# The last shared expert unit behind the routed tiles, with two-batch gather buffers beside it

### What is the reference?

```python
x = x + tanh(g_xattn) * ssm(ctx, layernorm(x))      # scan over 512 steps, 4 batches
x = x + attention(rms(x, w_ln1))                    # 16 heads, causal
h = rms(x, w_ln2).reshape(4 * 512, 512)
probs = softmax(h @ w_router)
top_w, top_i = top_k(probs, 2)                      # 2 of 8 experts per token
combine = sum(one_hot(top_i, 8) * top_w, axis=1)
y = (silu(h @ w_gate_e) * (h @ w_up_e)) @ w_down_e  # each expert: 512 -> 352 -> 512
routed = sum over e of y[e] * combine[:, e]
sh = silu(h @ w_sh_gate) * (h @ w_sh_up) @ w_sh_down  # shared expert: 512 -> 1408 -> 512
out = x + routed + sh * sigmoid(h @ w_sh_eg)
```

### Which lines change?

Only three shared units (`NSB`) run ahead of the routed tiles. The fourth runs behind them: its weights take the place of a 24th tile's, its activations have buffers of their own (`lah`, `lal`), and the halves of batches 1 to 3 are loaded again, into `hah_odd` and `hal_odd` or over `hah0` and `hal0`. `yab` holds two batches instead of four; the gathers of batches 2 and 3 wait until the additions of batches 0 and 1 are done. TensorE does the first gate and up product of the unit, then the last tile's down product, then the rest. GpSimd's gathers stand between its low parts of the unit, in one queue; VectorE's additions of gathered rows of a batch (`combine`) stand between its activations.

```diff
+NSB = NSH - 1
...
+        s9 = ExitStack()
+        end = arena(s9)
+        lah = end("lah", [P, 2, SHORT, L], f32r)
+        lal = end("lal", [P, 2, SHORT, L], f32r)
+        end("gap", [P, GW + DW - 4 * SHORT * L])
+        yab = end("yab", [P, 2, T4, 2, H])
+        s9.close()
...
-        s7 = ExitStack()
-        yab = arena(s7)("yab", [P, NX, 2, H])
-        s7.close()
...
+        s10 = ExitStack()
+        odd = arena(s10)
+        odd("tile_rows", [P, 2, 2, H])
+        hah_odd = odd("hah_odd", [P, KC, L], f32r)
+        hal_odd = odd("hal_odd", [P, KC, L], f32r)
+        s10.close()
...
-            return NCH if u < NSH - 1 else SHORT
-
-        SHARED = sum(parts(u) for u in range(NSH)) * B
-        steps = [(u, b, c) for u in range(NSH) for b in range(B) for c in range(parts(u))]
+            return NCH if u < NSB else SHORT
+
+        SHARED = sum(parts(u) for u in range(NSB)) * B
+        steps = [(u, b, c) for u in range(NSB) for b in range(B) for c in range(parts(u))]
+
+
+        ENDING = SHARED + NCH * NT
+        JOB_E = NSB + NT
...
+                    if i + 2 <= NT:
+                        next_weights(NSB + i + 2, NSB + i, expert(i + 2) if i + 2 < NT else NE + NSB)
                     if i + 2 < NT:
-                        next_weights(NSH + i + 2, NSH + i, expert(i + 2))
                         sp.wait_ge(t_tr, 2 * i + 2)
                         tile_rows(i + 2)
                     if i >= 2:
                         tile_out(i - 2)
                 tile_out(NT - 2)
-                tile_out(NT - 1)
+                for b in range(1, B):
+                    sp.wait_ge(gu_mm, ENDING + SHORT * (b - 1))
+                    for j, part in enumerate((hah_odd, hal_odd) if b % 2 else (hah0, hal0)):
+                        sp.dma_start(part[:].bitcast(f32), hhd[j, b]).then_inc(hh_ld[b], 16)
+                    if b == 1:
+                        tile_out(NT - 1)
                 for b in range(B):
                     sp.wait_ge(comb, 2 * T4 * (b + 1))
+                    sp.wait_ge(d_acc, NX * NSB + T4 * (b + 1))
                     sp.dma_start(out[b], xs[:, T4 * b:T4 * b + T4, :]).then_inc(stored, 16)
...
+                def last_gate_up(s):
+                    b, c = divmod(s, SHORT)
+                    n, r = ENDING + s, NT % 2
+                    if b and c == 0:
+                        pe.wait_ge(hh_ld[b], 64)
+                    pe.wait_ge(f_a, n - 1)
+                    for up, bk in ((0, FG), (1, FU)):
+                        o = up * EW + c * P
+                        mm = split_product(bk[n % 2][:],
+                                           [lambda j, w=w: w[:, j, o:o + P] for w in (wgh[r], wgl[r])],
+                                           [lambda j, w=w: w[:, j, :] for w in
+                                            ((hah_odd, hal_odd) if b % 2 else (hah0, hal0))], KC,
+                                           *([] if s or up else [weights(JOB_E)]))
+                    mm.then_inc(gu_mm, 1)
+
+                def last_down(b):
+                    r = NT % 2
+                    pe.wait_ge(wdh_s, NCH * JOB_E + NCH)
+                    down_split(pe, JOB_E, 1)
+                    down_split(pe, JOB_E, 2)
+                    pe.wait_ge(f_ah, ENDING + SHORT * (b + 1))
+                    pe.wait_ge(f_al, ENDING + SHORT * (b + 1))
+                    for tt in range(T4):
+                        m = NX * NSB + T4 * b + tt
+                        if b == 0 and tt < 2:
+                            pe.wait_ge((y_sa, y_sv)[tt], NT)
+                        else:
+                            pe.wait_ge(d_acc, m - 1)
+                        split_product(FD[m % 2][:],
+                                      [lambda c, w=w: w[:, b % 2, c, tt * P:(tt + 1) * P] for w in (lah, lal)],
+                                      [lambda c, w=w: w[:, c, :] for w in (wdh[r], wdl[r])], SHORT).then_inc(d_mm, 1)
...
+                for s in range(SHORT * B):
+                    last_gate_up(s)
+                    if s == 0:
+                        tile_down(NT - 1)
+                    if s % SHORT == SHORT - 1 and s >= SHORT:
+                        last_down(s // SHORT - 1)
+                last_down(B - 1)
...
+                def last_tanh(s):
+                    n = ENDING + s
+                    act.wait_ge(gu_mm, n + 1)
+                    act.wait_ge(f_a, n - 1)
+                    nc.scalar.activation(ft[:, n % 2, :], FG[n % 2][:], ACT.Tanh, scale=0.5).then_inc(f_t, 1)
+
+                def last_round(s):
+                    b, c = divmod(s, SHORT)
+                    n = ENDING + s
+                    act.wait_ge(f_a, n + 1)
+                    if s == 0:
+                        for k in range(KC):
+                            gate_up_split(act, JOB_E - 1, k)
+                        for k in range(1, NCH):
+                            down_split(act, JOB_E - 1, k)
+                    if c == 0 and b >= 2:
+                        act.wait_ge(d_mm, NX * NSB + T4 * (b - 1))
+                    nc.scalar.activation(lah[:, b % 2, c, :], fa[:, n % 2, :], ACT.Copy).then_inc(f_ah, 1)
...
+                def last_act(s):
+                    n = ENDING + s
+                    dve.wait_ge(f_t, n + 1)
+                    nc.vector.scalar_tensor_tensor(ft[:, n % 2, :], ft[:, n % 2, :], 1.0, FG[n % 2][:],
+                                                   ALU.add, ALU.mult).then_inc(f_p, 1)
+                    dve.wait_ge(f_p, n + 1)
+                    dve.wait_ge(f_ah, n - 1)
+                    dve.wait_ge(f_al, n - 1)
+                    nc.vector.tensor_tensor(fa[:, n % 2, :], FU[n % 2][:], ft[:, n % 2, :], ALU.mult).then_inc(f_a, 1)
+
+                def combine(b):
+                    dve.wait_ge(y_in[b % 2], 16 * 2 * T4 * (b // 2 + 1))
+                    for j in range(2):
+                        for tt in range(T4):
+                            t = T4 * b + tt
+                            if j:
+                                dve.wait_ge(comb, 2 * T4 * b + tt + 1)
+                            else:
+                                dve.wait_ge(d_acc, NX * NSB + t + 1)
+                            nc.vector.scalar_tensor_tensor(xs[:, t, :], yab[:, b % 2, tt, j, :], w01[:, j, t:t + 1],
+                                                           xs[:, t, :], ALU.mult, ALU.add).then_inc(comb, 1)
...
+                for s in range(SHORT * B):
+                    last_act(s)
+                    if s == 0:
+                        tile_out(NT - 1)
+                    if s == 3:
+                        shared_add(NSB, 0)
+                    if s == 4:
+                        combine(0)
+                    if s == 5:
+                        shared_add(NSB, 1)
+                        combine(1)
+                for b in range(2, B):
+                    shared_add(NSB, b)
+                    combine(b)
...
+                def last_rest(s):
+                    b, c = divmod(s, SHORT)
+                    n = ENDING + s
+                    pool.wait_ge(f_ah, n + 1)
+                    nc.gpsimd.tensor_tensor(lal[:, b % 2, c, :], fa[:, n % 2, :], lah[:, b % 2, c, :].bitcast(f32),
+                                            ALU.subtract).then_inc(f_al, 1)
+
+                def gather(b, first, end_):
+
+                    for r in range(first, end_):
+                        tt, j = divmod(r, 2)
+                        nc.gpsimd.indirect_dma_start(yab[:, b % 2, tt, j, :], None, yg, bass.IndirectOffsetOnAxis(
+                            ap=slot[:, j, T4 * b + tt:T4 * b + tt + 1], axis=0)).then_inc(y_in[b % 2], 16)
...
+                last_rest(0)
+                last_rest(1)
                 for i in range(2):
                     pool.wait_ge(y_st[i], 16 * ((NT + 1 - i) // 2))
-                for t in range(NX):
-                    for j in range(2):
-                        nc.gpsimd.indirect_dma_start(yab[:, t, j, :], None, yg,
-                                                     bass.IndirectOffsetOnAxis(ap=slot[:, j, t:t + 1], axis=0)
-                                                     ).then_inc(y_in[t // (2 * T4)], 16)
+                gather(0, 0, 4)
+                last_rest(2)
+                gather(0, 4, 8)
+                gather(1, 0, 2)
+                last_rest(3)
+                gather(1, 2, 8)
+                last_rest(4)
+                last_rest(5)
+                pool.wait_ge(comb, 2 * T4)
+                gather(2, 0, 8)
+                last_rest(6)
+                pool.wait_ge(comb, 4 * T4)
+                gather(3, 0, 4)
+                last_rest(7)
+                gather(3, 4, 8)
 
             for row, value in ((mhalf, -0.5), (eps5, 1e-5), (eps6, 1e-6), (mone, -1.0), (perh, 1.0 / H)):
                 nc.gpsimd.memset(row[:], value).then_inc(rows_made, 1)
```

More of the change, by code:

```diff
@@ L304, in raw_of @@
         def raw_of(job):
-            if job < NSH:
+            if job < NSB:
                 return 0, job
```

(94 more changed lines are left out.)

### What does the profiler show before the change?

How to read it: one execution, slowest core, us unless ns; L and a number is a source line. 1 busy time by engine, 2 the same in 40 slices (tenths; PEclk the granted TensorE clock), 3 DMA queues, 4 the chain that set the end, 5 groups by cost and what they waited for, 6 DMA issues and landing times.

```text
span 1994.3 us, 26460 instructions
## 1 busy us (share of the span) xinstructions
PE 1549.9 (78%) x9104; PEld 1186.7 (60%) x9104; DVE 1219.9 (61%) x1730; ACT 888.4 (45%) x1973; POOL 785.4 (39%) x744
## 2 busy tenths in 40 slices
PE   5345967778777779677777778899999999999940
PEld 2234544455545556445554456778787789999940
DVE  4789579986589875799834443332323366666614
ACT  4442456662556644566613651121212266666610
POOL 0684245541355421555311111244212245555543
PEclk8555977888967889788977878999999999999975
DMA  5520001210001101011011017331101077777535
GB/s 199 216 80 16 22 16 32 69 39 27 22 27 59 48 27 33 17 48 43 33 69 43 32 33 282 114 100 74 59 1 56 13 265 265 237 255 262 197 105 180
DMA packets 91508, 185.24 MB, mean 93 GB/s; under 512 B 8608, under 2 KB 25504, under 8 KB 88816
## 3 DMA queue, kind: packets, MB, share of 16 engines
q1 hardware_dynamic: 86256, 166.77, 24.5%
q0 software_dynamic: 5120, 16.78, 2.6%
HBM read 129.92 MB, written 53.61 MB: 92 GB/s over the span
## 4 chain that ended last, share of the span: by engine, by line
PE 42%; DVE 6%; issue 5%; ACT 3%; POOL 2%; DMA 1%; SPq 0%; DVEq 0%; ACTq 0%; POOLq 0%
PE scores L504 22%; PE bank L504 13%; DVE HS L1288 2%; POOL yab L1834 2%; PE scores L623 1%; PE bank L636 1%; PE bank L651 1%; DVE YA L1298 1%; PE bank L801 1%; ACT EX L975 1%; PE bank L568 1%; ACT PT L983 1%; ACT bank L940 1%; DVE nm L1340 1%; PE scores L626 1%
## 5 line engine op out<-in xcount | busy, mean ns | idle before, releaser
L1676 POOL TENSOR_TENSOR GB<-DU,BB 128x512 f32<-128x512 f32 x256 | 327.5, 1292 | 139.2 <-DVE HS L1288 83.3
L568 PE MATMUL bank<-ident,HS 128*128 128x128 f32 x896 | 190.7, 350 | 181.3 <-DVE YA L1298 126.8
L1288 DVE TENSOR_TENSOR_SCAN HS<-bank,GB 128x512 f32<-128x512 f32 x224 | 270.1, 1206 | 34.2 <-ACT bank L940 15.5
L568 PEld LDWEIGHTS bank<-ident,HS 128*128 128x128 f32 x896 | 128.6, 176 | 232.1 <-DVE YA L1298 167.6
L940 ACT ACTIVATE bank<-DL,aneg 128x512 f32<-128x512 f32 x224 | 155.0, 692 | 139.7 <-DVE HS L1288 138.1
L1298 DVE SCALAR_TENSOR_TENSOR YA<-bank,Ct,YA 128x512 f32<-128x512 f32 x224 | 164.4, 734 | 27.5 <-PE bank L568 25.0
L983 ACT ACTIVATE PT<-bank 128x128 f32<-128x128 f32 (+3 forms) x256 | 110.3, 431 | 111.7 <-PE bank L636 110.7
L504 PE MATMUL scores<-xth,wgh 128*128 128x256 f32 x552 | 157.9, 286 | 2.3 <-DVE fa L1585 1.2
L1791 POOL TENSOR_TENSOR fal<-fa,fah 128x512 fp32r<-128x512 f32 x44 | 56.8, 1290 | 258.9 <-ACT fah L1151 258.7
L504 PE MATMUL scores<-xth,wgl 128*128 128x256 f32 x552 | 156.1, 283 | 0.0
L504 PE MATMUL scores<-xtl,wgh 128*128 128x256 f32 x552 | 156.0, 283 | 0.0
(11 more groups left out here) (224 smaller groups left out, 3759.4 us busy)
## 6 DMA issues: line engine op xcount, KB each, us to landing
wgr<-wffn_in SPq DMA_DIRECT2D x108, 384.0 KB, 6.4
wdr<-wffn_in SPq DMA_DIRECT2D x81, 256.0 KB, 3.2
BB<-b_scratch SPq DMA_DIRECT2D x64, 256.0 KB, 3.2
xg<-V SPq DMA_DIRECT2D x1, 11776.0 KB, 39.6
xr<-xg SPq DMA_DIRECT2D x23, 512.0 KB, 5.9
yg<-ysb SPq DMA_DIRECT2D x23, 512.0 KB, 6.6
xa<-x_in SPq DMA_DIRECT2D x16, 256.0 KB, 4.6
wraw<-watt_in SPq DMA_DIRECT2D x4, 1024.0 KB, 7.6
```

Of the source, the lines that this page charges most:

```text
L568: mm = nc.tensor.transpose(state_bank(s, q)[:, et * P:(et + 1) * P], HS[:, n % 2, et, tt * P:(tt + 1) * P], ident[:])
L1288: nc.vector.tensor_tensor_scan(HS[:, n % 2, et, :], decay_bank(s, k), GB[:, k % 4, :], 0.0, ALU.mult, ALU.add).then_inc(scan_done, 1)
L1676: nc.gpsimd.tensor_tensor(GB[:, k % 4, :], DU[:, et, :], BB[:, n % 2, :], ALU.mult).then_inc(gb_ready, 1)
```

### How long did it take before?

| | |
|---|---|
| measured, median of 3 | 1993.9 us |
| profiled execution, its own time | 1996.05 us |
| its span | 1994.3 us |
| PE, DVE, ACT, POOL busy | 1549.9, 1219.9, 888.4, 785.4 us |
| PE busy, granted clock, 1700 to 1800 us | 100%, 1.00 |
| PE busy, granted clock, 1910 to 1950 us | 7.61 of 40 us, 0.64 |
| PE busy, granted clock, 1950 to 1995 us | none, 0.50 |
| low part of an activation by POOL (`fal`), 128x512, mean | 1290 ns |
| stores of the output, 1024 KB each, median to landing | 3.9 us |
| gathers, median to landing | 3.6 us |
| moved in all, 1910 to 1995 us | 13.65 MB, mean 161 GB/s |

### Did it help?

Change in run time: -2.8%.

The changed kernel took 1942.3 us (median of 4 runs, 1938.13 to 1945.42) against 1996.1 us (median of 4) for the kernel before in the same comparison: ratio 0.9722, interval 0.9694 to 0.975. The forecast was 1941 us.

The account below looks back on a forecast made before the run. TensorE sets the pace until the last routed down product, then a serial tail; moving the unit brings the point before it to 1846.7 us, plus 91 us through GpSimd's queue, plus 3 for loads: 1941 us, range 1926 to 1960.

Parts of the forecast that it names:

- The unit's price in its old place: Ahead of the routed tiles: the last shared unit takes 16.7 us for each of four batches, 66.8 us in all.
- GpSimd's queue sets the end of the tail: Behind the last routed down product but one: GpSimd has more to do than TensorE's about 70 us; tail 91 us.
- The repeated loads: Beside the first two batches' gathers: 6 MB of kept halves loaded again may hold them up; 3 us added.
- Start of the gathers: In the tail: first product 5.4, last tile's down product 4.1, copy 0.7, store 3.4 let gathers begin after 14 us.
- waits on a free buffer: Among the tail's gathers on GpSimd: 1 to 2 us added for waiting until a buffer is free.
- Slack of VectorE's queue: In the tail: VectorE's in-order queue, a batch's additions ahead of the next activation, has slack of some us.

### Why was the prediction right?

The last shared unit was forecast to shorten everything ahead of the tail by 66.8 us and to lengthen the tail from 76.7 + 4.1 = 80.8 to 94 us (91 and 3 for the loads), a net gain of 53 and a time of 1941 us. The medians gave 53.8 us (1996.1 to 1942.3). The direction and the mechanism were right: work moved beside a serial tail. The closeness of the number is in part luck. What was saved ahead was 73.4 us, 6.6 more than forecast, and the tail was 101.8 us, 7.8 more than forecast; the two errors nearly cancel.

**Main cause of the outcome.** The unit costs over 70 us in its old place and 21 us in its new one. Behind the routed tiles the kernel has a serial tail in which TensorE was idle after the last tile's down product: store of the last tile, gathers, additions. From the end of the last routed down product but one to the end it took 80.8 us before and 101.8 with the unit in it, and the expert stage ahead of that point fell from 700.0 to 626.6 us. With the gathers and their additions put behind the whole unit, the kernel took 1974.7 us and that tail 134.8. So of the gain of 53.8 us about 32 come from the gathers running between the unit's low parts (a low part is GpSimd's subtraction that leaves the rest of an activation). The other 20 stay with all gathers behind the last low part: there the tail grows by only 54.0 us, for 73.4 saved ahead. Most of that is overlap too. An estimate from this kernel's one trace: the unit with the last tile's down product (4.1 us) ended 71.3 us behind the point named above, so the unit took about 67 us there, some 6 less than in its old place; the last tile's copy and store, 4.5 us, ran beside its first products; and its last down products and additions ran 7.8 us beside the first gathers.

**The unit's price in its old place: mis-sized.** The forecast took four batches at 16.7 us, 66.8. With the last unit left out of the kernel before, the same stage was 70.2 us shorter, and in the changed kernel 73.4. The step that failed was taking the price from the period of the middle batches. Between the third unit's last down product (it ended at 1529.03 us) and the first tile's first product (1601.59) lay 72.6 us. The chain that ended last in the kernel before, at the end of the unit:

```profile
1589.01 0.94 DVE wgl L1459
1589.95 0.67 DVE xs L1567
1590.67 4.35 PE bank L504 x12
```

The end of the unit costs more than a middle batch: there VectorE makes low parts of the next weights (`wgl`) ahead of the additions (`xs`) for which TensorE waits, 3.8 us, and the 12 products behind that wait took 4.35 us for the 3.02 of the middle batches. TensorE's waits for VectorE's additions from 1150 us to the first tile were 16.6 us before and 12.9 after.

**GpSimd's queue sets the end of the tail: right.** With only half of the gathers the tail fell to 91.5 us and GpSimd left the chain that ended last; in the changed kernel the queue of gathers, stalls and low parts fills it from 1842 us until the last gather at 1923, and TensorE waits 10.2 us for the low part that is stuck in it.

**The repeated loads: right in kind, mis-sized.** The forecast allowed them 3 us. Without them, with the halves of the first batch used for all four, the stalls between gathers (GpSimd issues nothing, and the profile shows nothing that it waits for) fell from 30.5 to 24.2 us and the tail by 7.0. From 1852 to 1856 us the DMA engines were full at 423 GB/s with the loads and moved 70 GB/s without.

**Start of the gathers: wrong, and almost without price.** The forecast counted the low parts in GpSimd's queue at their 1.29 us each, with no wait for their activations. It had the first gather 14 us after the end of the last routed down product but one; it came at 19.2, because the low part of the unit's second product stands ahead of it in GpSimd's in-order queue and waits 8.2 us for its activation. But with four gathers moved ahead of that low part, the first one started at 13.3 us and the tail was only 1.1 us shorter: the queue waited 3.8 us at the third low part instead, and its first stall ended at almost the same time, 35.7 us for 36.4. Some 5 us saved at the head of the queue are not 5 us saved. The 1 to 2 us put down for waits on a free buffer did not show: in the tail GpSimd's gathers have stalls before them, 30.5 us, and no wait.

**Slack of VectorE's queue: partly right.** The forecast left VectorE's order, a batch's additions ahead of the next activation, some us of slack. It costs TensorE 3.2 us, off the chain that ended last. With half of the gathers it costs 6.4, on the chain, and with the slower products behind these waits it keeps the tail from falling to the 83 to 86 us expected for that kernel.

**What the traces add and the change did not make.** The changed kernel's profiled execution reached the expert stage 5.6 us earlier than that of the kernel before (1207.9 for 1213.5 us). The seven traces spread from 1205.5 to 1213.5 there, also for kernels that differ only behind it, so those 5.6 us of the spans' difference (58.0 us) are not gain of the change.

### What carries over to other kernels?

If a kernel ends with a serial chain of transfers and small operations, independent work put beside it costs only what it adds to the queue that sets the chain's end: here over 70 us of work for 21 us of tail. Price a unit in its old place between the end of what precedes it and the start of what follows it, not by its steady period, and charge the new place for every transfer that the move has to repeat, here 7 us for 6 MB. In an in-order queue a start moved forward pays only as far as nothing further back in the queue waits for an event that did not move with it.

### What did the runs show of the hardware?

**An addition on VectorE takes over twice its time beside a low part on GpSimd.** The addition of a gathered row, with two operands in SBUF, took at most 750 ns in the kernel before; in the changed one the longest took 2089. The timeline of the changed kernel, VectorE and then GpSimd (start us, length us, engine, line, operation, idle before):

```profile
1874.28 1.97 DVE L1695 SCALAR_TENSOR_TENSOR xs<-yab,w,xs 128x512 f32<-128x512 f32 x1 [0.60 <-DMA yab<-yg,slot]
...
1874.38 1.30 POOL L1917 TENSOR_TENSOR lal<-fa,lah 128x512 fp32r<-128x512 f32 x1
```

1.97 us is about the sum of one low part (1.30) and one addition (0.74). Over 32 additions the busy time rose from 21.4 to 24.1 us. In the kernel with all gathers and their additions behind the unit's low parts, the additions took 747 ns in the mean and 21.6 us in all. The Trainium skill, "SBUF — State Buffer", section "SBUF: two separate sides", describes the pair of ports that VectorE and GpSimd share as an exclusive lock, which a VectorE operation with two SBUF inputs also takes against a GpSimd operation that reads SBUF. The length of the addition agrees with that; it is the addition that waited, though its record starts 0.10 us before the low part's.

**A short wait costs clock behind it.** The changed kernel in stretches of four microseconds (us, length, PE busy (x instructions started), PEld, DVE, ACT, POOL, granted clock, DMA share, GB/s); PE is TensorE:

```profile
1880.00:1884.00 4.00, 1.08 (x5) 0.90 (x6) 3.49 (x6) 0.63 (x1) 1.96 (x2) 0.99 0.77 245
1884.00:1888.00 4.00, 4.00 (x12) 3.15 (x11) 1.19 (x2) 0.00 (x0) 0.39 (x1) 0.58 0.59 237
1888.00:1892.00 4.00, 4.00 (x19) 3.27 (x19) 1.34 (x3) 0.00 (x0) 3.82 (x4) 1.00 0.22 66
```

TensorE was busy for 1.08 of 4 us, and in the next 4 us the granted clock was 0.58, mostly its lower level of 1.2 GHz: 12 products started where the following stretch, at 1.00 and 2.4 GHz, has 19. After the wait of 10.2 us its products took 0.63 us each at first and 0.39 later. In the stretch shown this lay off the chain that ended last. With half of the gathers it lay on it: behind a wait of 4.1 us 12 products took 5.50 us, at a granted clock of 0.50, where 12 took 3.03 before the wait.

**The gathers' stalls.** In the kernel before GpSimd stalls 23.6 us in 32 gathers, with nothing else to do. 15.4 us of it are four long stalls, behind every seven to nine gathers; two of them (start us, length us; "issue" is time in which the engine waited for nothing that the profile shows):

```profile
1942.46 3.31 issue
...
1957.36 5.42 issue
```

The long stalls are longer where other transfers share the DMA engines. In the first of these the DMA engines moved 143 GB/s; beside the second, 347 GB/s, the first output store ran, issued at 1955.9 us. With all gathers behind the unit, where no repeated load runs beside them, three long stalls beside output stores took 5.2 us each (289 to 292 GB/s), and one without a store 3.28. Beside the repeated loads the first one took 7.49 us, and 3.31 without the loads. What exactly ends a stall was not tried.
